# An attention and feed-forward kernel whose engines each follow one written-out order of steps

## The chip, the cores and the metric

The kernel runs on 8 cores of one Trainium2 chip. Every core takes 512 of the 4096 rows (four tiles of 128 rows, t = 0 to 3), the context of its batch and a copy of all weights; the cores never speak to each other. Each core has five engines that run their own instruction streams side by side and meet only at semaphores: TensorE (PE; PEld is its weight load), VectorE (DVE), ScalarE (ACT), GpSimd (POOL), and SyncE (SP), which here only issues DMAs. The metric is device time in microseconds (us) of the slowest core, as a median of runs.

## The reference

Layer norms without weights, two cross attentions and two feed-forward parts, all with a residual. In short:

```python
x = x + xattn0(layernorm(x), ctx, Wq, Wkv, Wo)        # 16 heads of 32, softmax over 154 context rows, then @ Wo.T
h = square(relu(layernorm(x) @ W_fc.T)); y = h @ W_proj.T   # 512 -> 2048 -> 512
x = x + spikes(y) / 5       # five steps: mem = 0.9 * mem + y - reset, count how often mem > 1
x = x + xattn1(layernorm(x), ctx, ctx, Wq, bq, Wk, bk, Wv, bv)   # one head of 512, softmax(q @ k.T) @ v
x = x + (layernorm(x) @ CB.T) * (SCB / 127) + bias
```

## The kernel before

**Arithmetic.** A product of full precision is three matmuls: each operand is split in a high part (a cast, by ACT) and a low part (the rest, by DVE for what lies in PSUM, by POOL for weights), and `split_matmul` (lines 93 to 95) adds hi times hi, hi times lo and lo times hi. So nearly every product has the chain PE, ACT (hi), DVE (lo), PE. Names ending in `_hi` and `_lo` are such pairs.

**Stages of a core.** (1) Norm "a" of the four tiles: DVE statistics (L620, L625), POOL 1/std (L379, L382), DVE apply (L633), PE transposes (L896), ACT and DVE split (L484, L638). (2) First attention: 16 score tiles s = 4 g + t (g is a group of four heads; PE L981, six matmuls each), each followed by DVE's maximum (L702), ACT's exponents (L527), DVE's reciprocal (L745) and POOL's normalising (L417, L418). Score tiles have two slots in PSUM, so tile s waits for the exponents of s - 2. Between them PE computes the queries of the next group (`q_part`), turns the probabilities (`transpose_probs`, L992, copied out by DVE L710) and multiplies by the values (L1002, L1005), then the output product into `psum_rows`. (3) Norm "b"; the second attention's keys, values and folded weights (L1030, L1041, L1054) are put in between. (4) Feed-forward: for each of 16 slices f, `hidden(f)` (12 matmuls of 512 columns) then ACT relu (L577), DVE square (L814), ACT hi (L583), DVE lo (L646), and `project(f, t)` for four tiles. (5) Tail: DVE's spike counting in ten instructions a tile (L832), norm "c", scores, softmax and values of the second attention, norm "d", the last linear (L93 to L95 with `cb`), `finish` (L874) and the stores (SP L363).

**What sets the order.** Each engine executes its instructions in the order written. For stages 1 to 4 this order comes from loops over a step counter s common to all engines (`for s in range(STEPS + DRAIN)`), with small tables (`Q_PARTS`, `PT_AT`, `PV_AT`, `WEIGHTS_AT`) that say which extra step goes to which s. The tail has four written lists, `TAIL_PE`, `TAIL_ACT`, `TAIL_DVE` and `TAIL_POOL`. `TAIL_PE` holds `keep_busy` steps: L1201 multiplies ones by ones into a bank that nobody reads, 14 matmuls in all. `warm` (L902) does the same 16 times at the start.

**The queue of transfers.** All DMAs are issued by SP in one order: rows of x, then the first weights, and 44 weight blocks through a ring of seven buffers `raw`, a buffer being reused when POOL has made its low part. SP stores tile 0, 1, 2, 3 in that order, each after `out_ready[t]` (L361 to L363); the fourth in two halves.

Of the kernel before, what the change touches and what calls it, by code (L numbers as in the profile page):

```python
# [13 lines left out]
P = 128  # L14
# [37 lines left out]
for _f in range(NF):  # L52
# [9 lines left out]
TAIL_PE = [("project", 0, 0, 8), ("project", 1, 0, 8), ("project", 2, 0, 6), ("turn_c", 0), ("project", 3, 0, 1),  # L62
           ("project", 2, 6, 8), ("project", 3, 1, 3), ("scores", 0), ("project", 3, 3, 5), ("turn_c", 1),
           ("project", 3, 5, 8), ("turn_p", 0), ("scores", 1), ("keep_busy", 4), ("turn_c", 2), ("values", 0), ("keep_busy", 2), ("turn_p", 1),
           ("keep_busy", 4), ("scores", 2), ("keep_busy", 4), ("turn_c", 3), ("values", 1), ("turn_p", 2), ("scores", 3), ("turn_d", 0), ("values", 2),
           ("turn_p", 3), ("linear", 0), ("turn_d", 1), ("values", 3), ("turn_d", 2), ("linear", 1), ("turn_d", 3),
           ("linear", 2), ("linear", 3)]
TAIL_ACT = [("turn_c", 0), ("softmax", 0), ("turn_c", 1), ("turn_p", 0), ("turn_c", 2), ("softmax", 1), ("turn_p", 1),
            ("softmax", 2), ("turn_c", 3), ("turn_p", 2), ("turn_d", 0), ("softmax", 3), ("turn_p", 3), ("turn_d", 1),
            ("turn_d", 2), ("turn_d", 3)]  # L70
TAIL_DVE = [("neurons", 0, 0), ("neurons", 0, 1), ("neurons", 0, 2), ("stats_c", 0), ("neurons", 1, 0), ("apply_c", 0),
            ("neurons", 1, 1), ("neurons", 1, 2), ("turn_c", 0), ("stats_c", 1), ("neurons", 2, 0), ("apply_c", 1),
            ("neurons", 2, 1), ("softmax", 0), ("neurons", 2, 2), ("turn_c", 1), ("stats_c", 2), ("neurons", 3, 0),
            ("apply_c", 2), ("turn_p", 0), ("neurons", 3, 1), ("softmax", 1), ("neurons", 3, 2), ("turn_c", 2),
            ("stats_c", 3), ("middle", 0), ("turn_p", 1), ("apply_c", 3), ("softmax", 2), ("stats_d", 0),
            ("turn_c", 3), ("middle", 1), ("apply_d", 0), ("turn_p", 2), ("softmax", 3), ("stats_d", 1), ("turn_d", 0),
            ("middle", 2), ("apply_d", 1), ("turn_p", 3), ("stats_d", 2), ("apply_d", 2), ("turn_d", 1), ("middle", 3),
            ("stats_d", 3), ("turn_d", 2), ("apply_d", 3), ("finish", 0), ("finish", 1), ("turn_d", 3), ("finish", 2),
            ("finish", 3)]
# [59 lines left out]
def cross_attention_ffn_twice(nc, ctx, dram, out):  # L139
# [159 lines left out]
    def blocks_at(s):  # L299

        return [(g, b) for g in range(NG) for b in range(NB) if T * g + PT_AT[b] == s]

    def values_group(s):

        return next((g for g in range(NG) if T * g + PV_AT == s), None)

# [61 lines left out]
    def _(pool):  # L368
# [30 lines left out]
        for t in range(T):  # L399
            inverse_std("a", t)  # L400
# [837 lines left out]
```

## Time and profile before

| what | value |
|---|---|
| median of 3 runs | 219.88 us (219.64 to 220.22) |
| the profiled execution | 219.22 us |
| its span on the slowest core (core 1) | 217.7 us |
| spans of the eight cores | 215.5 to 217.7 us |
| mean granted TensorE clock | 1.000 on cores 0, 2, 5; 0.992 on the others |
| busy of the span, core 1 | PE 92%, PE weight load 72%, DVE 61%, POOL 51%, ACT 41% |
| bytes moved | 17.97 MB |

The span goes from the first to the last instruction of a core; the execution's own time has 1.5 us around it. The busy shares are means over five stages that have different limits, so the rows further down are taken stage by stage. A matmul's end is modelled from its start, so two matmuls can overlap in the busy time, and the start-to-start distance is the better price of one.

### The profile page before, as it was taken

The numbers are of one execution on the slowest core, as the hardware profiler recorded it, in microseconds if no ns is written. First come the engines' busy times: TensorE is split into PE (matmuls) and PEld (weight loads), VectorE is DVE, ScalarE is ACT, GpSimd is POOL, SyncE is SP. The second block draws the span as 40 slices with busy tenths as digits, with TensorE's granted clock in tenths as the row PEclk, the third lists the DMA queues.
The fourth block names the chain that finished last, engine by engine and source line by source line (L and its number), as shares of the span: only waits on it lengthen the run. The fifth ranks groups of instructions, "written<-read, shape, count | busy, mean of one in ns | idle before, by whom it ended". The sixth has DMA issues, their size and how long they took to land.

```text
span 217.7 us, 3864 instructions; the slowest of 8 cores (215.5 to 217.7 us)
## 1 busy us (share of the span) xinstructions
PE 201.0 (92%) x1084; PEld 156.4 (72%) x1084; DVE 132.7 (61%) x252; ACT 90.1 (41%) x252; POOL 111.0 (51%) x133
## 2 busy tenths in 40 slices
PE   7579996997999997999999999999999999999785
PEld 7467564373838756888888888887788888887564
DVE  3693567367874249827754553337657787978752
ACT  2346788667543011655754544454460012222210
POOL 2543559945456003489876774449956111114450
PEclk9999999699999999999999999999999999999999
DMA  6997013308501100036575655530000000000022
GB/s 132 263 317 190 2 48 98 99 0 217 218 3 40 58 0 3 0 88 155 178 160 148 148 145 125 164 98 2 3 0 0 0 3 0 2 2 3 0 96 96
DMA packets 11172, 17.97 MB, mean 83 GB/s; under 512 B 1296, under 2 KB 4240, under 8 KB 11024
## 3 DMA queue, kind: packets, MB, share of 16 engines
q1 hardware_dynamic: 11152, 17.73, 30.0%
q8 instruction: 9, 0.15, 0.3%
q14 instruction: 11, 0.09, 0.1%
HBM read 16.68 MB, written 1.05 MB: 81 GB/s over the span
## 4 chain that ended last, share of the span: by engine, by line
PE 75%; DVE 9%; issue 6%; ACT 3%; POOL 3%; DMA 3%; SPq 0%; DVEq 0%; POOLq 0%; ACTq 0%
PE psum_rows L93 10%; PE psum_rows L94 10%; PE psum_rows L95 10%; PE psum_q L93 6%; PE psum_q L95 5%; PE psum_q L94 5%; PE psum_o L93 4%; PE psum_o L95 3%; PE psum_o L94 3%; PE psum_rows L981 3%; DMA x_rows<-x 3%; ACT exps L527 2%; PE psum_tr L992 2%; PE psum_o L1002 2%; DVE stats L620 2%
## 5 line engine op out<-in xcount | busy, mean ns | idle before, releaser
L379 POOL TENSOR_SCALAR var_eps<-mean_var 128x1 f32<-128x1 f32 x16 | 3.9, 246 | 49.6 <-DVE mean_var L625 49.6
L527 ACT ACTIVATE exps<-psum_rows,minus_max 128x154 f32<-128x154 f32 x64 | 24.1, 393 | 12.1 <-DVE minus_max L702 11.2
L373 POOL TENSOR_TENSOR fc_lo<-raw,fc_hi 128x512 fp32r<-128x512 f32 x16 | 21.8, 1372 | 10.2 <-ACT fc_hi L480 10.1
L417 POOL TENSOR_TENSOR probs<-exps,inv_sum 128x512 f32<-128x512 f32 x16 | 16.6, 1040 | 17.9 <-DVE inv_sum L745 17.9
L93 PE MATMUL psum_rows<-pr_hi,h_hi 128*128 128x512 f32 x64 | 25.2, 394 | 0.0
L94 PE MATMUL psum_rows<-pr_lo,h_hi 128*128 128x512 f32 x64 | 25.0, 391 | 0.0
L95 PE MATMUL psum_rows<-pr_hi,h_lo 128*128 128x512 f32 x64 | 24.9, 390 | 0.0
L373 POOL TENSOR_TENSOR pr_lo<-raw,pr_hi 128x512 fp32r<-128x512 f32 x16 | 21.5, 1348 | 6.5 <-ACT pr_hi L480 6.5
L646 DVE TENSOR_TENSOR h_lo<-hidden_rows,h_hi 128x512 fp32r<-128x512 f32 x16 | 15.0, 936 | 14.1 <-ACT h_hi L583 14.1
L702 DVE TENSOR_REDUCE minus_max<-psum_rows 128x4 f32<-128x616 f32 x16 | 12.7, 797 | 10.1 <-PE psum_rows L981 9.7
L710 DVE COPY pt<-psum_tr 128x512 f32<-128x512 f32 (+1 forms) x20 | 13.0, 683 | 6.9 <-PE psum_tr L992 6.9
L832 DVE SCALAR_TENSOR_TENSOR x_rows<-psum_rows,x_rows 128x256 f32<-128x256 f32 x40 | 14.1, 417 | 3.5 <-PE psum_rows L95 3.3
L594 ACT CAST xt_hi<-psum_tr 128x512 fp32r<-128x512 f32 x8 | 4.7, 586 | 26.3 <-PE psum_tr L1150 26.3
L583 ACT CAST h_hi<-hidden_rows 128x512 fp32r<-128x512 f32 x16 | 9.9, 621 | 12.1 <-DVE hidden_rows L814 12.1
L95 PEld LDWEIGHTS psum_rows<-pr_hi,h_lo 128*128 128x128 f32 x64 | 12.0, 188 | 2.6
L93 PEld LDWEIGHTS psum_rows<-pr_hi,h_hi 128*128 128x128 f32 x64 | 12.0, 188 | 2.6
L93 PE MATMUL psum_o<-xt_hi,fc_hi 128*128 128x512 f32 (+1 forms) x36 | 13.5, 375 | 0.4 <-DVE hidden_rows L814 0.4
L94 PEld LDWEIGHTS psum_rows<-pr_lo,h_hi 128*128 128x128 f32 x64 | 12.0, 188 | 2.5
L93 PE MATMUL psum_q<-xt_hi,fc_hi 128*128 128x512 f32 (+1 forms) x36 | 13.4, 372 | 0.2 <-DVE hidden_rows L814 0.2
L814 DVE SCALAR_TENSOR_TENSOR hidden_rows<-psum_o,hidden_rows 128x512 f32<-128x512 f32 x8 | 5.5, 688 | 12.9 <-ACT hidden_rows L577 12.9
L94 PE MATMUL psum_q<-xt_lo,fc_hi 128*128 128x512 f32 (+1 forms) x36 | 13.3, 370 | 0.0
L95 PE MATMUL psum_o<-xt_hi,fc_lo 128*128 128x512 f32 (+1 forms) x36 | 13.3, 370 | 0.0
(184 smaller groups left out, 525.0 us busy)
## 6 DMA issues: line engine op xcount, KB each, us to landing
raw<-weights SPq DMA_DIRECT2D x44, 256.0 KB, 2.9
x_rows<-x SPq DMA_DIRECT2D x4, 256.0 KB, 4.2
wv_sb<-wv SPq DMA_DIRECT2D x2, 512.0 KB, 8.0
wq_sb<-wq SPq DMA_DIRECT2D x1, 1024.0 KB, 9.5
out<-x_rows SPq DMA_DIRECT2D x3, 256.0 KB, 2.1
wk_sb<-wk SPq DMA_DIRECT2D x1, 512.0 KB, 5.4
wk_sb<-wk SPq DMA_DIRECT2D x1, 384.0 KB, 7.8
bv_rows<-bv SPq DMA_DIRECT2D x1, 256.0 KB, 6.6
```

The source lines that it names most:

```text
L93: nc.tensor.matmul(out, stat[0], mov[0], start=start, stop=False)
L94: nc.tensor.matmul(out, stat[0], mov[1], start=False, stop=False)
L95: return nc.tensor.matmul(out, stat[1], mov[0], start=False, stop=stop)
L373: nc.gpsimd.tensor_tensor(lo, raw[:, j % RAW_RING], hi.bitcast(F32), ALU.subtract).then_inc(w_lo_done, 1)
L417: nc.gpsimd.tensor_tensor(first, tile[:, :, 0:P], scale.to_broadcast([P, GH, P]), ALU.mult)
L527: ins = nc.scalar.activation(exps[:, s % 2, h * CTX:(h + 1) * CTX], score_slot(s)[:, h // 2, (h % 2) * CTX:(h % 2 + 1) * CTX], ACT.Exp, bi ...
L583: nc.scalar.copy(h_hi[:, f % HELD], hidden_rows[:, f % 3]).then_inc(h_hi_done, 1)
L646: nc.vector.tensor_tensor(to, source, hi.bitcast(F32), ALU.subtract).then_inc(done, 1)
L702: nc.vector.tensor_reduce(minus_max[:, s], score_slot(s).rearrange("p a (h c) -> p a h c", h=2), AX_X, ALU.max, negate=True).then_inc(max_ ...
L710: nc.vector.tensor_copy(pt[0:SIZE[b], (NB * g + b) % PT_RING], bank(turn)[0:SIZE[b]]).then_inc(tr_done, 1)
L832: nc.vector.scalar_tensor_tensor(out=x_rows[:, t, cols], in0=psum_rows[:, t, cols], scalar=thresholds[n], in1=x_rows[:, t, cols], op0=ALU. ...
L981: mm = nc.tensor.matmul(score_slot(s)[:, two], q[half, g % 2, rows], k[half, g].rearrange("p a n -> p (a n)"), start=(step == 0), stop=(st ...
```

## The change

The step counter is gone. Every helper that a loop called now works on the smallest piece (`keys(part, i)`, `hidden(f, k, half)`, `project(f, t)`, `out` of one tile and one group, `neurons(t, n)` for one threshold, `inv` apart from the softmax), and four lists, `ORDER_PE`, `ORDER_ACT`, `ORDER_DVE` and `ORDER_POOL`, name every piece once, over the whole kernel. Pieces carry the waits that the old order had made needless. The `keep_busy` steps don't stand in the list any more; the 16 of `warm` do. SP's program and all arithmetic are the same. `COPIED_BY_ACT` is empty, so the new semaphore `pt_by_act` is never used.

```diff
-DRAIN = 5
-Q_PARTS = [((), (0,), (1, 2), (3,))] + [((0,), (1, 2), (3,), ())] * (NG - 2)
-PT_AT = (5, 6, 6, 7, 7)
-PV_AT = 8
-           ("project", 3, 5, 8), ("turn_p", 0), ("scores", 1), ("keep_busy", 4), ("turn_c", 2), ("values", 0), ("keep_busy", 2), ("turn_p", 1),
...
+ORDER_PE = [("warm", 12), ("turn", "a", 0), ("warm", 2), ("turn", "a", 1), ("warm", 2), ("keys", 0), ("turn", "a", 2),
...
+    ("turn_probs", 0, 4), ("scores", 9), ("q", 3, 3), ("scores", 10), ("turn_probs", 1, 0), ("values_of", 0),
...
+ORDER_DVE = [("stats", "a", 0), ("moments", "a", 0), ("stats", "a", 1), ("moments", "a", 1), ("stats", "a", 2),
+    ("stats", "a", 3), ("apply", "a", 0), ("moments", "a", 2), ("apply", "a", 1), ("moments", "a", 3),
...
 TURNS = [("a", t) for t in range(T)]
-for _s in range(STEPS + DRAIN):
-    TURNS += [("p", g, b) for g in range(NG) for b in range(NB) if T * g + PT_AT[b] == _s]
+TURNS += [("p", g, b) for g in range(NG) for b in range(NB)]
 TURNS += [("b", t) for t in range(T)]
...
+    def evicted(turn):
+        if turn in COPIED_BY_ACT:
+            return pt_by_act, COPIED_BY_ACT.index(turn) + 1
+        return tr_done, DVE_TURNS.index(turn) + 1
...
+        def queries_hi(g):
+            if g >= 2:
+                act.wait_ge(s_filled, T * (g - 1))
+            product_hi(q_filled, g + 2, q_hi[:, g % 2], psum_q[:], q_hi_done)
...
+        def finish(t, i=0):
+            cols = out_parts(t)[i]
             dve.wait_ge(biased, t + 1)
-            for i, cols in enumerate(out_parts(t)):
-                dve.wait_ge(f_filled, t + i + 1)
...
+            dve.wait_ge(f_filled, t + i + 1)
...
-        for s in range(STEPS + DRAIN):
-            g, t = divmod(s, T)
-            if s < STEPS:
-                scores(s)
...
-        def hidden(f, rows=slice(0, ROWS)):
+        def hidden(f, k, half=None):
...
+            if k == 0:
+                if f >= 2:
+                    pe.wait_ge(sq_done, f - 1)
+                else:
+                    pe.wait_ge(m_lo_done, 2 - f)
+                weight_ready(pe, "fc", f)
+                pe.wait_ge(*evicted(("b", 1 if half == 0 else 3)))
...
         def project(f, t):
-            rows, slot = slice(t * P, (t + 1) * P), f % HELD
...
             pe.wait_ge(h_lo_done, f + 1)
             weight_ready(pe, "pr", f)
-            for t in range(T):
-                mm = project(f, t)
-            mm.then_inc(proj_done, 1)
...
+            if f == 0:
+                pe.wait_ge(x1_done, t + 1)
...
+        for kind, *which in ORDER_PE:
+            parts[kind](*which)
```

**DVE at the start.** Before, the statistics of a tile (BN_STATS, BN_AGGR) and the normalising of an earlier one (`xn`) take turns as the rows of x land:

```order
L620 BN_STATS stats<-x_rows 128x6
L625 BN_AGGR mean_var<-stats 128x2
L633 TENSOR_SCALAR xn<-x_rows,mean_var,rstd 128x512
L620 BN_STATS stats<-x_rows 128x6
L625 BN_AGGR mean_var<-stats 128x2
```

Of the change, at the same place on DVE, where the first row is tile 1:

```order
L658 BN_STATS stats<-x_rows 128x6
L663 BN_AGGR mean_var<-stats 128x2
L658 BN_STATS stats<-x_rows 128x6 x2
L671 TENSOR_SCALAR xn<-x_rows,mean_var,rstd 128x512
L663 BN_AGGR mean_var<-stats 128x2
```

The statistics of tiles 2 and 3 (the "x2") have moved ahead of the normalising of tile 0.

**PE in the first attention.** Before, score tile 8 (`k0` times `q`, three rows), one part of the last queries, then the product of group 0 with the values (`v_sb`, `v_rest`); `ident,probs` are turned probabilities:

```order
L992 MATMUL psum_tr<-ident,probs 104x128 x4
L981 MATMUL psum_rows<-k0_hi,q_hi 128x308 x2
L981 MATMUL psum_rows<-k0_lo,q_hi 128x308 x2
L981 MATMUL psum_rows<-k0_hi,q_lo 128x308 x2
L93 MATMUL psum_q<-xt_hi,wq_hi 128x512
L94 MATMUL psum_q<-xt_lo,wq_hi 128x512
L95 MATMUL psum_q<-xt_hi,wq_lo 128x512
L1002 MATMUL psum_o<-pt,v_sb 32x512 x4
L1005 MATMUL psum_o<-pt,v_rest 128x512
```

Of the change, on PE up to the same product with the values (the score tile here is number 10, the queries are their last part):

```order
L171 MATMUL psum_q<-xt_hi,wq_hi 128x512
L172 MATMUL psum_q<-xt_lo,wq_hi 128x512
L173 MATMUL psum_q<-xt_hi,wq_lo 128x512
L959 MATMUL psum_rows<-k0_hi,q_hi 128x308 x2
L959 MATMUL psum_rows<-k0_lo,q_hi 128x308 x2
L959 MATMUL psum_rows<-k0_hi,q_lo 128x308 x2
L971 MATMUL psum_tr<-ident,probs 128x128 x4
L981 MATMUL psum_o<-pt,v_sb 32x512 x4
L984 MATMUL psum_o<-pt,v_rest 128x512
```

All queries of the last group and score tiles 9 and 10 have moved ahead of the first product with the values.

**DVE at the end.** Before, `finish` runs tile by tile (two whole tiles, the low part of the last turned tile, then tile 2 and the two halves of tile 3):

```order
L874 SCALAR_TENSOR_TENSOR x_rows<-x_rows,psum_rows 128x512 x2
L843 TENSOR_TENSOR xt_lo<-psum_tr,xt_hi 128x4x128
L874 SCALAR_TENSOR_TENSOR x_rows<-x_rows,psum_rows 128x512
L874 SCALAR_TENSOR_TENSOR x_rows<-x_rows,psum_rows 128x256
L874 SCALAR_TENSOR_TENSOR x_rows<-x_rows,psum_q 128x256
```

Of the change, the last rows of DVE; the list names them tiles 2 and 1, half of tile 3, tile 0, other half of tile 3:

```order
L820 TENSOR_TENSOR xt_lo<-psum_tr,xt_hi 128x4x128
L849 SCALAR_TENSOR_TENSOR x_rows<-x_rows,psum_rows 128x512 x2
L849 SCALAR_TENSOR_TENSOR x_rows<-x_rows,psum_rows 128x256
L849 SCALAR_TENSOR_TENSOR x_rows<-x_rows,psum_rows 128x512
L849 SCALAR_TENSOR_TENSOR x_rows<-x_rows,psum_q 128x256
```

All five `finish` pieces have moved behind the last low part, and tile 0 has moved from the first place to the fourth, while SP still waits for tile 0 first.

## Rows read from the trace of the kernel before

**Rows 1.** The page of core 1: its first line and the engines' busy time.
```profile
span 217.7 us, 3864 instructions; the slowest of 8 cores (215.5 to 217.7 us)
PE 201.0 (92%) x1084; PEld 156.4 (72%) x1084; DVE 132.7 (61%) x252; ACT 90.1 (41%) x252; POOL 111.0 (51%) x133
```

**Rows 2.** Busy time by stretch, core 1; the first row names the columns.
```profile
core 1: us, PE busy (x) PEld busy (x) DVE busy (x) ACT busy (x) POOL busy (x), PEclk, DMA share, GB/s
19.70:60.00 40.30, 36.97 (x220) 23.08 (x218) 25.29 (x52) 28.76 (x125) 25.93 (x34) 0.96 0.34 99
60.00:96.75 36.75, 34.52 (x202) 25.51 (x201) 20.62 (x40) 10.78 (x28) 14.64 (x21) 1.00 0.08 23
96.75:158.27 61.52, 61.25 (x264) 49.41 (x265) 32.36 (x39) 31.53 (x56) 45.38 (x34) 1.00 0.47 121
182.60:214.90 32.30, 29.43 (x188) 25.11 (x186) 24.83 (x53) 6.36 (x16) 9.70 (x16) 1.00 0.07 25
...
38.31:44.00 5.69, 5.69 (x25) 2.20 (x25) 1.74 (x4) 3.54 (x15) 5.18 (x7) 0.70 0.38 95
```

**Rows 3.** The chain of waits of 36 to 44 us: start, duration, what.
```profile
36.66 0.62 ACT q_hi L491
...
37.37 0.70 DVE q_lo L646
```

**Rows 4.** PE in order of time, 34 to 48 us: start, duration, idle before.
```profile
38.31 0.41 PE L981 MATMUL psum_rows<-k_hi,q_hi 64*128 64x308 f32 x2 [1.97 <-DVE q_lo L646]
...
38.94 0.79 PE L93 MATMUL psum_q<-xt_hi,wq_hi 128*128 128x512 f32 x1
...
40.51 1.92 PE L1002 MATMUL psum_o<-pt,v_sb 128*32 128x512 f32 x8
```

**Rows 5.** PE in order of time in the feed-forward, two neighbours.
```profile
108.17 0.40 PE L94 MATMUL psum_o<-xt_lo,fc_hi 128*128 128x512 f32 x1
108.41 0.40 PE L95 MATMUL psum_o<-xt_hi,fc_lo 128*128 128x512 f32 x1
```

**Rows 6.** Spans and mean granted clock of one other core.
```profile
core 2: 215.5 us, clock 1.000
```

**Rows 7.** DVE and ACT in order of time, the first 9 us.
```profile
6.06 0.55 DVE L633 TENSOR_SCALAR xn<-x_rows,mean_var,rstd 128x512 f32<-128x512 f32 x1 [0.32 <-POOL rstd L382]
...
7.59 0.69 DVE L620 BATCH_NORM_STATS2 stats<-x_rows 128x6 f32<-128x512 f32 x1 [0.98 <-DMA x_rows<-x]
...
8.96 0.69 DVE L620 BATCH_NORM_STATS2 stats<-x_rows 128x6 f32<-128x512 f32 x1
...
9.08 0.62 ACT L480 CAST wq_hi<-raw 128x512 fp32r<-128x512 f32 x1 [1.02 <-DMA raw<-weights]
```

**Rows 8.** The filler line L1201, and PE in order of time around one filler.
```profile
L1201 PE MATMUL psum_tr<-ones x28: 272/275/311, 184.6 to 191.6; 128*128 128x128 f32 x28
...
190.81 1.09 PE L1201 MATMUL psum_tr<-ones 128*128 128x128 f32 x8
191.73 0.60 PE L1150 MATMUL psum_tr<-ident,xn 128*128 128x128 f32 x4
```

**Rows 9.** PE in order of time near the end: two turns of norm "d".
```profile
204.40 0.63 PE L1150 MATMUL psum_tr<-ident,xd 128*128 128x128 f32 x4 [1.54 <-DVE xt_lo L843]
208.86 0.63 PE L1150 MATMUL psum_tr<-ident,xd 128*128 128x128 f32 x4 [1.05 <-DVE xd L633]
```

**Rows 10.** Last `finish`, its store; issue of x loads; landing of x loads, of stores.
```profile
215.18 0.42 DVE L874 SCALAR_TENSOR_TENSOR x_rows<-x_rows,psum_q 128x256 f32<-128x256 f32 x1 [0.97 <-PE psum_q L95]
215.68 0.33 SPq L363 DMA_DIRECT2D out<-x_rows  x1
...
1.05 1.80 SPq L331 DMA_DIRECT2D x_rows<-x  x4
...
DMA to landing us min/median/max: 2.7/4.2/5.6
...
DMA to landing us min/median/max: 1.7/2.0/2.1
```

More of the change, by code:

```diff
@@ L297, in score_slot, with copied @@
         return psum_rows[:, 2 * (s % 2):2 * (s % 2) + 2, 0:2 * CTX]
[L299 to L305, printed above, removed]
+    def evicted(turn):
+        if turn in COPIED_BY_ACT:
+            return pt_by_act, COPIED_BY_ACT.index(turn) + 1
+        return tr_done, DVE_TURNS.index(turn) + 1
+    def copied(engine, g):
+        for b in range(NB):
+            engine.wait_ge(*evicted(("p", g, b)))
     def tile_of_keys(b):
@@ L491, in product_hi, with keys_hi @@
             nc.scalar.copy(to, source).then_inc(done, 1)
-        def keys_hi(part):
+        def keys_hi(part, two):
             act.wait_ge(k_filled, part + 1)
@@ L810, in residual_times_steps, with square @@
             nc.vector.tensor_scalar(x_rows[:, t], x_rows[:, t], float(LIF_STEPS), None, ALU.mult).then_inc(x1_scaled, 1)
-        for f in range(NF):
+        def square(f):
             dve.wait_ge(relu_done, f + 1)
@@ new lines, in _ @@
+        parts = {"stats": statistics, "moments": norm_moments,
+                 "apply": lambda n, t: norm_apply(n, t, xd if n == "d" else xn), "rows_lo": lambda n, t: rows_lo((n, t), t),
+                 "keys_lo": keys_lo, "first_q_lo": first_queries_lo, "q_lo": queries_lo, "max": maxima, "inv": reciprocal,
+                 "pt": probs_copy, "rests": values_of_rests, "o_lo": outputs_lo, "keys1": keys1, "bv_x5": bv_times_steps,
+                 "values1": values1, "residual1": residual1, "m_lo": folded_lo, "square": square, "h_lo": hidden_lo,
+                 "query_bias": query_bias_step, "x1_x5": residual_times_steps, "neurons": neurons,
+                 "turn_c": lambda t: turn_rows("c", t), "softmax": softmax, "turn_p": turn_p, "inv1": reciprocal1,
+                 "middle": middle, "turn_d": lambda t: turn_rows("d", t), "finish": finish}
@@ L884, in _ @@
+        for kind, *which in ORDER_DVE:
+            parts[kind](*which)
     @block.tensor
@@ L1185, in values_out, with linear @@
             mm.then_inc(o1_filled, 1)
-        def linear(t):
+        def linear(t, i=0):
             pe.wait_ge(turn_lo_done["d"], t + 1)
@@ L1201, in keep_busy @@
                 nc.tensor.matmul(psum_turn["d"][:, 0:P], ones[:], ones[:], start=True, stop=True)
-        parts = {"keep_busy": keep_busy, "project": project_held, "turn_c": lambda t: turn_rows("c", t, xn), "scores": scores1, "turn_p": turn_p,
-                 "values": values_out, "turn_d": lambda t: turn_rows("d", t, xd), "linear": linear}
-        for kind, t, *pieces in TAIL_PE:
-            parts[kind](t, *pieces)
+        parts = {"warm": warm, "turn": transpose_rows, "keys": keys, "first": first_product, "q": q_part,
+                 "values_first": values_of_first, "values_rests": values_of_rests, "scores": scores, "turn_probs": transpose_probs,
+                 "values_of": values, "out": output_product, "keys1": keys1, "values1": values1, "folded": folded,
+                 "hidden": hidden, "keep_busy": keep_busy, "project": project, "turn_c": lambda t: turn_rows("c", t, xn),
+                 "scores1": scores1, "turn_p": turn_p, "values": values_out, "turn_d": lambda t: turn_rows("d", t, xd),
+                 "linear": linear}
+        for kind, *which in ORDER_PE:
+            parts[kind](*which)
 def kernel(**inputs):
```

561 lines of the change are left out of this document (234 added, 327 removed), and 3 rows, old and new, of the table ORDER_DVE.

## The prediction

> **What bounds the kernel now.** I read the page's engine line first [rows 1]: PE is busy 201.0 of 217.7 us, nobody else comes near (DVE 132.7). The busy time by stretch comes next, because the stages have different limits [rows 2]. Where four stretches end: score tiles and their softmax to 60.00 us, the rest of the first attention and norm "b" to 96.75, the feed-forward to 158.27, and the tail, of which 182.60 to 214.90 comes after the last projection. The reader is to see that PE has 61.25 of 61.52 us in the feed-forward: nothing is to be had there. It is idle 40.30 - 36.97 = 3.3 us in the first stretch, 36.75 - 34.52 = 2.2 us in the second, and 32.30 - 29.43 = 2.9 us in the last. The first stretch has also lost clock: granted 0.96, and 0.70 in the 5.69 us from 38.31. Between the two levels of 1.2 and 2.4 GHz a mean of 0.70 is mostly time at the lower one, after a wait.
>
> The order of waits there is in the chain and in PE's timeline [rows 3, 4]. ACT makes q_hi at 36.66, behind the exponents of tile 6 and a weight cast; DVE makes q_lo at 37.37; PE sat idle 1.97 us before score tile 8 at 38.31. Then three matmuls of a query part take 40.51 - 38.94 = 1.57 us, where neighbours in the feed-forward start every 0.24 us [rows 5], so 0.7 for three. That is what the lower level costs: 2.2 times.
>
> **The change, part by part.** All sums are against the profiled execution: span 217.7 us, 219.22 in all. The median is 219.88, so 0.66 is added at the end.
>
> *A, the start.* DVE's statistics of tiles 2 and 3 now stand ahead of the normalising of tile 0. That ran at 6.06; the rows of tile 2 ended a wait only at 7.59 and tile 3's statistics started at 8.96 in the old order [rows 7]. In the new one they follow each other: 7.59 + 2 x 0.69, so tile 0 is normalised near 9.0 instead of 6.06, 2.9 us late. Its turn, ACT's high part and DVE's low part follow, so by my walk the first query product slides by about 0.7 us and the first score tile by 2.5. ACT too now queues more weight casts early, each behind a landing (the first ended a wait at 9.08). But PE doesn't stand: the keys of groups 1 to 3 have been moved in front of the first scores. With them in the hole, the same list of PE work is done some 0.5 us late. Bounds 0 and +2.5; I take +0.5, because the first score tiles' softmax has PE's second query product and first parts beside it.
>
> *B, score tiles.* Walking the new lists by hand with the durations of the rows, PE's next piece nearly always has its inputs: the last parts of queries 2 stand one score tile earlier, so their q_lo comes before tile 8 is due; the first product with the values comes after score tile 10 and waits for nobody. That takes away the 3.3 us idle and the clock loss behind it, 0.30 x 5.69 = 1.7: -5.0 together. The ends are -5.0 and 0. What is late next is ACT, at 28.76 of 40.30 us, DVE 25.29 and POOL 25.93 [rows 2]; compressed into 35 us ACT stands at 82%, tight but below PE. Weight casts stand ahead of the first exponents and POOL's low parts 2 to 5 ahead of its first normalising, so work has moved to where these engines waited. SP's loads of the second attention wait for the last query part. That piece comes earlier, and its loads with it, beside no other load. A core whose clock did not fall, core 2, has a span of 215.5 [rows 6]; its 2.2 us less is another size of the same term.
>
> *C, to the feed-forward.* The output product is cut into 16 pieces (tile, group) that fill the waits for the last groups, and the first hidden slices are started on the rows that are split first. 2.2 us are idle there; I take all, -2.2. Ends -2.2 and 0.
>
> *D, feed-forward.* Hidden and project pieces are mixed singly. Idle is 0.27 us, I take -0.3. If a mixed piece stood too close behind its square, each of the slices 2 to 15 could wait; 0.2 us for each would be +2.8, the other end. The shortest distance I find in the list is three pieces, 9 x 0.24 = 2.1 us, against four in the old list's last slices, which waited for next to nothing.
>
> *E, the tail.* 28 filler records [rows 8] are gone; eight of them occupy 191.73 - 190.81 = 0.92 us, so all 3.2, less what only covered a wait. In the old order two turns of norm "d" waited 1.54 and 1.05 us [rows 9], since the last product with the values stood behind the first linear. It now stands ahead of it, which lets DVE's chain to tile 3 start sooner. I find new waits of some 2.9 us on the softmax chain, where the fillers stood, against 2.9 idle now plus about 1.4 that the overlap of busy spans hides. So -3.1 - 1.4 = -4.5. Ends: -6.1 (fillers and all idle time) and 0 (the waits come back where fillers were). Projections of tile 0 end later relative to the last slice than before, but DVE, 24.83 of 32.30 busy, has more of its spike counting under PE's projections than before.
>
> *F, the end.* `finish` of tile 0 is now DVE's last but one, and SP waits for tile 0 before any store. Last `finish` starts at 215.18, its store issues at 215.68 and the span ends at 217.7 [rows 10]. In the new order five stores issue one after another from about the last `finish`; the four loads of x issued in 1.80 us, 0.45 each, so the last of five leaves about 1.5 us later than now. Landing takes 1.7 to 2.1 for stores now; loads of this size issued together took up to 5.6 [rows 10]. Ends: +1.2 (issue alone) and +1.2 + 3.5 = +4.7; I take +1.5, near the issue row, as stores have the queues for themselves.
>
> Sum: +0.5 - 5.0 - 2.2 - 0.3 - 4.5 + 1.5 = -10.0. Span 207.7, execution 209.2, on the median 209.9 us. The added waits (score tile 1 and the second queries for the fourth tile's split, `project(0, t)` for the residual) are met by pieces that stand ahead of them, at nothing; uncovered, the first costs part of A's upper end.
>
> How full is PE? By its busy time it idles 8% [rows 1]. But weight loads fill 72% of the span, and only 49.41 of 61.52 us (80%) where PE never waits [rows 2], so by that count 1 - 72 / 80 = 10% is idle, 22 us. The Trainium skill (Perfetto Trace Analysis, section Identifying the Most-Contended Engine) says that matmul busy time misleads on headroom and weight-load busy time should be used. The trace agrees that they differ, but the long matmuls in four-byte arithmetic load few weights for their time, and the 6.06 us ahead of the first normalised tile [rows 7] and the 217.7 - 214.9 = 2.8 us behind the last matmul can't be had. By the one count the sum would be -10, by the other 22 - 9 = 13 us, which is R1's size.
>
> **The rivals.**
>
> *R1, more is recovered.* Busy spans overlap, so real idle time is longer than 3.3 + 2.2 + 2.9, and a list that saturates PE takes it back. For it: my walk found hardly a wait in B and C. Against: latencies that a walk rounds off. With -6.5 for B, -3.7 for C and -6.1 for E, the last by its own end and the others 1.5 us beyond theirs: +0.5 - 6.5 - 3.7 - 0.3 - 6.1 + 1.5 = -14.6, 205.3 us.
>
> *R2, waits come back.* Each engine's stream is rigid; one late piece holds everything behind it. For it: five engines at 60 to 82% in B with one piece of slack. Against: the old order had the same rigidity. If each of 14 score tiles waits 0.35 us, B is 0: 214.9 us.
>
> *R3, slower, the fillers held the clock.* In the tail softmax waits now are idle where ones were multiplied, at 184 to 191 us. The place is PE from the third turn of norm "c" on; if the granted clock falls there, a microsecond of matmuls costs 2.2 instead of 1 (rows 4, 5). The gain of 10.0 is gone when 10.0 / 1.2 = 8.3 us of the 29.43 - 3.2 = 26 us of matmuls in the tail run low. With 12 us, +14.4: 224.3 us. For it: the fall at 38 us came right after an idle of 1.97 us. Against: the 2.9 us of waits I expect come in pieces below 1.5, and the old tail waited 1.54 and 1.05 with the clock at 1.00. The Trainium skill (TensorE: Matmul & The Clock Gate, section What's actually happening) says that the throttled state is the default and activity releases it, which would make fillers worth their time; by that rule alone the time is R3's, and the fall at 38 us agrees with it.
>
> *R4, nothing.* DVE paces the tail and score tiles: gains of PE turn into waits for it, within 0.3% of before. Against: DVE at 25 of 40 and 25 of 32 us.
>
> **How the numbers follow.** Forecast 209.9 with its own range 207 to 213: chance 0.55. R1 0.13, R2 0.17, R3 0.09, R4 0.06. The range from R1's far side to R2's: 204 to 217; outside are R3, R4 and a little of R1. A measurement of this kernel tells 0.3% (0.7 us) from no change. Faster: 0.55 + 0.13 + 0.17 = 0.85; the same: 0.05 of R4's; slower: R3's 0.09 and the rest of R4's, 0.10.
>
> **What would show it.** In the changed profile: the first `xn` of DVE near 9 us (A); no idle of PE over 0.5 us and clock 1.00 between score tiles, 16 tiles over by about 56 us (B); first hidden slices over near 90 (C); the same 0.24 us pace for 61 us (D); the last linear ending 29 to 31 us after the last projection, clock 1.00 (E); five stores issued within 2.5 us at the very end (F). I am wrong if PEclk shows digits below 9 in the last fifth, if DVE's or ACT's stream has PE waiting in every score tile, or if the first score tile comes later than 18.5 us.

## The result: slower by 1.2%, where -4.5% was forecast

| | before | after | forecast |
|---|---|---|---|
| median, us | 220.05 (219.64 to 220.44, 4 runs) | 222.66 (222.27 to 223.13, 4 runs) | 209.9 (204 to 217) |
| ratio | 1 | 1.012, 95% interval 1.0092 to 1.0148 | 0.955 |
| span of the profiled execution, us | 217.7 | 220.7 | 207.7 |

The prediction was wrong, in its sign too. A few of the executions below, of the kernel before too, ran with a lower clock on a whole die (up to 240 us); they are in no ratio and in no median of runs 6, 8 and 11 or of before beside them. Here are the page of the changed kernel (core 5, the slowest) and its cores. The row PEclk has 40 slices of 5.5 us each:

```profile
span 220.7 us, 3940 instructions; the slowest of 8 cores (219.1 to 220.7 us)
...
PE 208.1 (94%) x1056; PEld 165.2 (75%) x1056; DVE 130.9 (59%) x252; ACT 88.8 (40%) x252; POOL 111.8 (51%) x133
...
PE   7399999999999999999999999999999879999991
...
PEclk9769999999999999999999999999999965555898
...
core 5: 220.7 us, clock 0.920
```

PE has 28 instructions fewer than in [rows 1] and is busy 7 us longer. That is no contradiction: its clock is 0.920 in the mean, against 0.992 on core 1 of before and 1.000 on its core 2 [rows 6]. The PEclk row shows where: five slices at 6 and 5, the first of them from 176.6 us on. This is what the prediction had named as the sign that it is wrong ("digits below 9 in the last fifth"). PE's own row reads 8 and 7 in two slices near 171 and 177 us and 9 in all behind them up to the last, and would hide it.

Busy time by stretch of the same core; the columns are those of [rows 2]:

```profile
8.00:16.00 8.00, 6.42 (x35) 6.42 (x36) 6.47 (x11) 3.58 (x7) 4.71 (x7) 0.59 1.04 328
16.00:100.00 84.00, 83.99 (x506) 61.30 (x505) 57.31 (x107) 51.48 (x179) 49.83 (x59) 1.00 0.34 90
100.00:170.00 70.00, 69.86 (x306) 56.40 (x305) 36.34 (x63) 23.23 (x42) 42.17 (x34) 1.00 0.30 80
170.00:175.00 5.00, 5.00 (x29) 4.04 (x28) 4.90 (x14) 1.60 (x3) 0.79 (x2) 1.00 0.00 0
175.00:180.00 5.00, 2.81 (x18) 2.48 (x18) 4.92 (x11) 1.52 (x5) 1.26 (x1) 0.84 0.01 2
180.00:205.00 25.00, 24.55 (x86) 21.03 (x86) 13.49 (x32) 4.71 (x13) 7.17 (x12) 0.50 0.00 1
```

From 16 to 170 us the change does all that was hoped: PE has no idle time from 16 to 100 us, where [rows 2] had 3.3 + 2.2. In 175 to 180 it stands still for 2.2 us, and for the 25 us after that it is granted 0.50, the level of 1.2 GHz, although it is recorded as busy for 24.55 of them. PE in order of time tells what it waited for:

```profile
172.96 0.39 PE L173 MATMUL psum_rows<-pr_hi,h_lo 128*128 128x512 f32 x1
173.26 0.63 PE L1072 MATMUL psum_tr<-ident,xn 128*128 128x128 f32 x4
...
175.22 0.28 PE L1087 MATMUL psum_q<-bqk_hi,ones_r 128*128 128x154 f32 x1
175.34 0.27 PE L1088 MATMUL psum_q<-bqk_lo,ones_r 128*128 128x154 f32 x1
177.52 0.63 PE L1072 MATMUL psum_tr<-ident,xn 128*128 128x128 f32 x4 [1.91 <-DVE xt_lo L820]
178.43 0.68 PE L1094 MATMUL psum_o<-ident,probs 128*77 128x128 f32 x2 [0.28 <-ACT probs L638]
...
181.38 0.41 PE L1087 MATMUL psum_q<-bqk_hi,ones_r 128*128 128x154 f32 x1
181.60 0.41 PE L1088 MATMUL psum_q<-bqk_lo,ones_r 128*128 128x154 f32 x1
...
215.92 0.28 PE L173 MATMUL psum_q<-cb_hi,xt_lo 128*128 128x256 f32 x1
```

The third turn of norm "c" waits 1.91 us for xt_lo. In the old order fillers stood ahead of this turn. These are rows of PE of before, core 1: the last projection, the fillers, the third turn, and the last matmul:

```profile
182.62 0.39 PE L95 MATMUL psum_rows<-pr_hi,h_lo 128*128 128x512 f32 x1
...
184.59 1.09 PE L1201 MATMUL psum_tr<-ones 128*128 128x128 f32 x8
185.52 0.60 PE L1150 MATMUL psum_tr<-ident,xn 128*128 128x128 f32 x4
...
214.80 0.28 PE L95 MATMUL psum_q<-cb_hi,xt_lo 128*128 128x256 f32 x1
```

The same pair of small matmuls (L1087, L1088) starts 0.12 us apart before that wait and 0.22 us behind it: a small matmul behind the wait costs nearly twice as much.

From these rows the whole difference can be told in three terms. (1) Up to the last projection: its last matmul starts at 172.96, before at 182.62: -9.7 us. (2) The tail, from there to the last matmul: 215.92 - 172.96 = 43.0 against 214.80 - 182.62 = 32.2 us: +10.8. (3) The end, from the last matmul's start to the span's: 4.8 against 2.9 us: +1.9. The sum is +3.0, the 220.7 - 217.7 of the spans.

The line between (1) and (2) doesn't cut the same work in both kernels. In the new list one turn of norm "c" and the first score product stand behind the last projection, in the old one ahead of it. By the rows above they take 2.2 us (from 173.26 to 175.34 + 0.12). With the same work on both sides of the line, (1) is about -7.5 us and (2) about +8.6.

### The profile page after: what moved, and what is told of

It reads as the page before. It is cut to its first block, busy times and chain, and to the rows that moved or that the text cites. A ratio compares the mean times of both kernels' runs of the same rounds, so it can differ in the third digit from the quotient of the medians.

```text
span 220.7 us, 3940 instructions; the slowest of 8 cores (219.1 to 220.7 us)
## 1 busy us (share of the span) xinstructions
PE 208.1 (94%) x1056; PEld 165.2 (75%) x1056; DVE 130.9 (59%) x252; ACT 88.8 (40%) x252; POOL 111.8 (51%) x133
## 3 DMA queue, kind: packets, MB, share of 16 engines
HBM read 16.68 MB, written 1.05 MB: 80 GB/s over the span
## 4 chain that ended last, share of the span: by engine, by line
PE 84%; DVE 5%; issue 5%; DMA 3%; ACT 0%; SPq 0%; DVEq 0%; ACTq 0%
PE psum_rows L171 10%; PE psum_rows L172 9%; PE psum_rows L173 9%; PE psum_q L171 7%; PE psum_q L173 6%; PE psum_q L172 6%; PE psum_rows L959 4%; PE psum_tr L971 4%; PE psum_o L171 3%; PE psum_o L172 3%; PE psum_o L173 3%; DVE x_rows L803 3%; DMA x_rows<-x 3%; PE psum_o L984 2%; PE psum_o L981 2%
## 5 line engine op out<-in xcount | busy, mean ns | idle before, releaser
L455 POOL TENSOR_TENSOR fc_lo<-raw,fc_hi 128x512 fp32r<-128x512 f32 x16 | 22.4, 1404 | 9.5 <-ACT fc_hi L547 9.4
L684 DVE TENSOR_TENSOR h_lo<-hidden_rows,h_hi 128x512 fp32r<-128x512 f32 x16 | 17.3, 1090 | 4.9 <-ACT h_hi L625 4.9
L788 DVE SCALAR_TENSOR_TENSOR hidden_rows<-psum_q,hidden_rows 128x512 f32<-128x512 f32 x8 | 5.5, 690 | 19.6 <-ACT hidden_rows L619 19.6
L602 ACT ACTIVATION_READ_ACCUMULATOR exps<-psum_rows,minus_max 128x1 f32 x64 | 13.5, 211 | 0.0
L172 PE MATMUL psum_o<-xt_lo,fc_hi 128*128 128x512 f32 (+1 forms) x36 | 13.3, 370 | 0.0
```

Source lines behind the costliest of these rows:

```text
L172: nc.tensor.matmul(out, stat[0], mov[1], start=False, stop=False)
L455: nc.gpsimd.tensor_tensor(lo, raw[:, j % RAW_RING], hi.bitcast(F32), ALU.subtract).then_inc(w_lo_done, 1)
L602: ins = nc.scalar.activation(exps[:, s % 2, h * CTX:(h + 1) * CTX], score_slot(s)[:, h // 2, (h % 2) * CTX:(h % 2 + 1) * CTX], ACT.Exp, bi ...
L684: nc.vector.tensor_tensor(to, source, hi.bitcast(F32), ALU.subtract).then_inc(done, 1)
```

## The experiments

Two theories stood at the start. *T*: PE's wait in the tail lets the granted clock fall, and the fillers had covered that wait. *O*, the rival: the order of the other engines in the tail is worse, and the clock is a companion. Later a third came in. *N*: more matmuls late in the kernel hold the clock, wherever they stand. `keep_busy` with n issues n multiplications of ones, each recorded as two matmuls; the expectations count these records. Each batch of four ran on one chip with its own runs of before (medians 220.77, 220.17, 219.68 us); ratios are to those. Before's own medians differ by up to 1.1 us from batch to batch, and so a difference in us across batches is no finer than that.

**1. The fillers put back into the changed order.**

```
-("scores1", 0), ("turn_c", 2), ...
+("scores1", 0), ("keep_busy", 4), ("turn_c", 2), ... ("keep_busy", 2), ("turn_p", 1),
+("keep_busy", 4), ("scores1", 2), ("keep_busy", 4), ("turn_c", 3), ...
```

> The changed order with the 14 multiplications of ones put back between the same neighbours as before (four behind the first scores of the second attention, two ahead of the turn of probabilities 1, four each ahead of scores 2 and of turn c 3). Theory T (PE's wait ahead of the turn of tile 2 lets the granted clock fall to 0.50, and it then stays there through the tail; ones multiplied in that wait hold it): clock 1.00 from 175 to 206 us, the last linear ends some 32 us behind the last projection instead of 43, time 222.7 - 11 = 211 to 213 us. Rival O (the new order of the tail itself makes PE wait, the low clock follows from whatever waits and fillers can't mend it): clock still at 0.50 to 0.60, time 222 to 226 us, the fillers' own 3 us on top.

Measured: 213.83 us, ratio 0.9715 (0.9661 to 0.9768). Giving PE 28 more matmuls makes the kernel 8.8 us faster. That is 0.8 us above what T had said. The wait for xt_lo is 0.98 us now, and the tail's clock is 1.00 on seven of the eight cores. O falls: no other engine's order was touched.

**2. The fillers taken out of the old order.**

```
-("scores", 1), ("keep_busy", 4), ("turn_c", 2), ... ("keep_busy", 4), ("turn_c", 3)
+("scores", 1), ("turn_c", 2), ... ("turn_c", 3)
```

> The kernel before with nothing but its 14 multiplications of ones removed. Theory T: the same fall as in the changed kernel, granted clock 0.50 from about 185 us on, time 226 to 232 us, since the rest of the tail runs at half speed. Rival O (the fillers only cost their 3 us in the old order, whose waits are short): clock stays at 1.00, 217 to 219 us.

Measured: 224.14 us (223.94 to 224.51) beside 220.77 of before (219.73 to 221.46): 3.4 us slower. So the 3.1 us that the forecast took for the fillers would have been a loss in the old order too. T had said 226 to 232 and missed: the clock fell near 190 us instead of 185, and was back between 203 and 207. In this execution one core escaped and is a control: cores 4 and 1 of this program, their span and clock, then PE in 190 to 195 us on each, in the columns of [rows 2]:

```profile
core 4: 221.3 us, clock 0.961
core 1: 215.9 us, clock 1.000
...
190.00:195.00 5.00, 4.80 (x17) 4.01 (x17) 2.98 (x8) 1.09 (x3) 1.34 (x3) 0.50 0.01 2
...
190.00:195.00 5.00, 4.89 (x34) 4.25 (x34) 3.78 (x9) 1.88 (x5) 0.79 (x2) 1.00 0.01 2
```

Nearly the same busy time, 17 matmuls against 34. (Over all five executions the mean clocks say that 15 of 40 cores escaped, but never the slowest one.) On core 4 the clock fell behind waits of PE that are each short:

```profile
185.45 0.63 PE L1150 MATMUL psum_tr<-ident,xn 128*128 128x128 f32 x4 [0.65 <-DVE xn L633]
188.18 0.41 PE L1172 MATMUL psum_o<-ident,probs 128*77 128x128 f32 x2 [0.70 <-ACT probs L603]
188.86 0.31 PE L93 MATMUL psum_q<-m_hi,xt_hi 128*128 128x154 f32 x1 [0.28 <-DVE xt_lo L843]
```

None is as long as the 1.54 us of [rows 9] behind which the clock stayed up. So one wait's length isn't the whole condition. Here the short waits follow each other among small matmuls.

**3. The start alone.** Norm "a" gets before's order on DVE.

```
-("stats", "a", 1), ("moments", "a", 1), ("stats", "a", 2), ("stats", "a", 3), ("apply", "a", 0), ...
+("stats", "a", 1), ("moments", "a", 1), ("apply", "a", 0), ("stats", "a", 2), ...
```

> The changed order with DVE's start as before (tile 0 is normalised ahead of the statistics of tiles 2 and 3, and so on). Theory S (the late start costs PE time through the idle of 3.9 us and the granted clock of 0.54 from 10 to 15 us, and moves all that follows): the first turn at 6.8 us, clock 1.00 up to 20 us, everything to the tail earlier by 1 to 2 us, time 221 us. Rival (the hole is filled by the keys anyway): within 0.3% of 222.7.

Measured: 223.08 us, ratio 1.0109 (1.0073 to 1.0145), no gain; S falls. The clock of 8 to 16 us does rise (to 1.00 on five cores and 0.79 to 0.84 on three, against 0.57 to 0.79 in the changed kernel), so the start is not what costs. What taught most was a core that kept its clock by itself. Core 7 and core 5 of this one execution, 178 to 206 us:

```profile
core 5: 218.7 us, clock 0.934
...
178.00:206.00 28.00, 27.55 (x102) 23.60 (x102) 14.38 (x34) 5.16 (x15) 8.99 (x14) 0.54 0.00 1
...
core 7: 209.5 us, clock 0.996
...
173.47 0.39 PE L173 MATMUL psum_rows<-pr_hi,h_lo 128*128 128x512 f32 x1
...
178.02 0.63 PE L1072 MATMUL psum_tr<-ident,xn 128*128 128x128 f32 x4 [1.91 <-DVE xt_lo L820]
...
204.89 0.28 PE L173 MATMUL psum_q<-cb_hi,xt_lo 128*128 128x256 f32 x1
...
178.00:206.00 28.00, 26.01 (x158) 21.90 (x158) 20.41 (x48) 7.32 (x19) 10.31 (x15) 1.00 0.01 4
```

Core 7 waits the same 1.91 us and does 158 matmuls in the time in which core 5 does 102. Its span, 209.5, is within 2 us of the forecast's 207.7. The fall is therefore likely after this wait, not certain. In the profiled executions of the changed kernel and of runs 3, 4, 7 and 9, which all have this wait, it came on 37 of 40 cores; by the mean clocks of all executions of the changed kernel and of runs 3, 4 and 9, 16 of 176 cores escaped. But the time of the kernel is that of its slowest core, and with eight cores one that falls is enough.

**4. The end alone.**

```
-("apply","d",3), ("turn_d",3), ("finish",2), ("finish",1), ("finish",3), ("finish",0), ("finish",3,1)]
+("apply","d",3), ("finish",0), ("finish",1), ("turn_d",3), ("finish",2), ("finish",3), ("finish",3,1)]
```

> The changed order with the five finish pieces in the order of the tiles, the first two ahead of the last low part, as before. Theory F (five stores leave one after another only when tile 0 is finished as the last but one): the span ends 2.8 us behind the last matmul instead of 4.5, time 222.7 - 1.7 = 221.0. Rival (the last store's landing sets the end whatever the order): 222.7, no change.

Measured: 221.44 us over 10 runs (220.61 to 222.48), ratio 1.0045 (1.002 to 1.007): 1.2 us below the changed kernel's 222.66, by medians of different batches; the expectation had 1.7. The span ends 219.9 - 217.04 = 2.9 us behind the start of the last matmul (core 1), as in before, instead of 4.8, which is term F. In the changed kernel five stores stand in one row of SP at the very end; here they are spread over 7 us. The rows of SP, that of the changed kernel first:

```profile
216.00 2.41 SPq L445 DMA_DIRECT2D out<-x_rows  x5
```
```profile
211.11 7.15 SPq L445 DMA_DIRECT2D out<-x_rows  x5
```

**5. Fillers in the one wait only.**

```
+("scores1", 0), ("keep_busy", 8), ("turn_c", 2), ("turn_p", 0), ...
```

> The order after, with 16 matmuls of ones (eight calls of keep_busy) in one place only: ahead of the third turn of norm c, where the trace of after shows PE waiting 1.91 us for xt_lo. Theory T (this one wait lets the granted clock fall, the two shorter ones behind it do not): the tail stays at clock 1.00, the fillers take 16 times 0.11 = 1.8 us, all inside the wait, and the time is that of the run with 14 fillers in four places, about 213 to 214 us. Rival W (it is the sum of the short waits after it that matters too): the clock still falls, only later, near the wait of the second P turn, and the time lies between, 216 to 220 us. Rival N (fillers help by their number, not by the place): 16 matmuls are fewer than 28, so most of the 9 us gain is lost, above 219 us.

Measured: 211.47 us (211.07 to 211.76), ratio 0.9584 (0.9542 to 0.9627): better than with all 14, and better than the 213 to 214 us expected. Sixteen matmuls in one place are worth 11.2 us. PE around them, and its clock in the tail, core 1:

```profile
176.64 1.99 PE L1123 MATMUL psum_tr<-ones 128*128 128x128 f32 x16
178.72 0.63 PE L1072 MATMUL psum_tr<-ident,xn 128*128 128x128 f32 x4
...
176.00:206.00 30.00, 28.72 (x182) 24.42 (x180) 22.69 (x51) 7.60 (x20) 11.76 (x17) 1.00 0.01 2
```

They end where the turn starts: the wait is filled and the turn is not late. W, that the shorter waits behind it matter too, falls: 0.28 and 0.86 us remain and the clock stays.

**6. The 28 filler matmuls between two late projections, where PE never waits.**

```
-("project", 9, 3), ("project", 10, 3), ("turn_c", 0),
+("project", 9, 3), ("keep_busy", 14), ("project", 10, 3), ("turn_c", 0),
```

> The order after, with the same 28 matmuls of ones as in the run with 14 fillers, but between two late pieces of the projection, where PE never waits. They cost 28 times 0.11 = 3.2 us of PE there. Theory T: PE's waits of the tail are as before, the clock falls to its lower level as in after, and the time is after's plus 3.2, 225 to 226.5 us. Rival N (the fillers help because there are more matmuls late in the kernel, wherever they stand): 213 to 217 us.

Measured: 213.41 us (213.20 to 213.60, three runs), ratio 0.9678 (0.9636 to 0.972), where T said 225 to 226.5. The expectation missed by 12 us and N's was met. Before taking N, the wait has to be looked at, core 7:

```profile
180.11 0.63 PE L1072 MATMUL psum_tr<-ident,xn 128*128 128x128 f32 x4 [0.83 <-DVE xt_lo L820]
```

It is 0.83 us, no longer 1.91: while PE multiplied ones, DVE worked off its spike counting and was less late with xt_lo. The experiment had moved two things, the number of matmuls and the wait, so it could tell T from N no more. Two others had to.

**7. The fillers of the three later places without the first.**

```
+("values", 0), ("keep_busy", 2), ("turn_p", 1), ("keep_busy", 4), ("scores1", 2), ("keep_busy", 4), ("turn_c", 3)
```

> The order after, with the fillers of the three later places alone (2 calls ahead of the second P turn, 4 ahead of the third scores, 4 ahead of the last turn of norm c), and none in the wait of 1.91 us for xt_lo. Theory T: the clock falls in or right behind that wait, near 178 to 181 us, as in after, and the 20 matmuls of ones then run at the lower level and cost more than 0.11 us each where they aren't in a wait: 222 to 227 us. Rival W (the later waits decide): the clock stays at 1.00, 213 to 215 us. Between the two, if the clock falls on some cores and recovers sooner: 217 to 221 us.

Measured: 218.71 us over 10 runs, ratio 0.995 (0.991 to 0.9989). Between the two, as was left open for cores that recover sooner; T's own 222 to 227 was too high. The wait of 1.91 us is there, the clock falls, and on all eight cores it is back at 1.00 by 190 us instead of about 205. Core 7:

```profile
190.00:195.00 5.00, 5.00 (x37) 4.30 (x37) 2.91 (x6) 1.34 (x4) 1.64 (x3) 1.00 0.00 0
```

So with fillers behind the fall it is shorter, and the one place ahead of it prevents it.

**8. No filler, but the wait shortened at its source.** In the changed kernel's trace DVE and POOL ahead of the wait read:

```profile
173.89 1.42 DVE L803 SCALAR_TENSOR_TENSOR x_rows<-psum_rows,x_rows 128x256 f32<-128x256 f32 x4
...
175.22 1.56 DVE L671 TENSOR_SCALAR xn<-x_rows,mean_var,rstd 128x512 f32<-128x512 f32 x1
175.23 1.26 POOL L455 TENSOR_TENSOR cb_lo<-raw,cb_hi 128x512 fp32r<-128x512 f32 x1 [0.24 <-ACT cb_hi L547]
176.70 0.68 DVE L820 TENSOR_TENSOR xt_lo<-psum_tr,xt_hi 128x512 fp32r<-128x512 f32 x1
```

This xn takes 1.56 us, elsewhere in the tail 0.53 to 0.55 (one such row of this run's trace below), and POOL's cb_lo runs beside it, from 0.01 us behind its start to 0.3 us before its end. The first row, 1.42 us of neuron pieces, stands ahead too, and half of it can follow. The Trainium skill (SBUF — State Buffer, section Who interferes with whom) says that VectorE in a two-port mode and GpSimd can't use their shared port pair together, and that the later one waits out the other's whole instruction. The trace agrees in size: 1.56 - 0.54 = 1.02 us more, beside a cb_lo of 1.26. It has the same twice more near the start: the xn at 12.05 and 14.09 us take 1.51 and 1.47 us beside POOL's wq_lo at 12.01 and 14.00, and the other nine of the twelve xn take 0.52 to 0.55.

```
 ACT : -("turn_c", 0), ("turn_c", 1), ("w_hi", 42)      +("turn_c", 0), ("w_hi", 42), ("turn_c", 1)
 POOL: -("rstd", "c", 2), ("w_lo", 42)                  +("w_lo", 42), ("rstd", "c", 2)
 DVE : -("neurons", 3, 0), ("neurons", 3, 1), ("apply", "c", 2), ("turn_c", 1), ("softmax", 0)
       +("neurons", 3, 0), ("turn_c", 1), ("apply", "c", 2), ("softmax", 0), ("neurons", 3, 1)
```

> The order after, no filler anywhere, but with PE's wait of 1.91 us shortened at its source. In the trace of after VectorE's xn of 1.56 us at 175.22 (0.54 us elsewhere) lies beside GpSimd's cb_lo (175.23 to 176.49), and two of the four neuron pieces (0.7 us) stand ahead of the xt_lo that PE waits for. Here cb_hi and cb_lo are issued one step earlier, xt_lo stands right behind two neuron pieces, and the other two behind the softmax maximum. Theory T2 (the length of this wait decides, whatever fills or shortens it): the wait becomes 0.3 to 0.8 us, the clock of the tail stays at 1.00, and the time is that of the run with fillers in that place or lower by up to 1.5 us, 210 to 212 us. Rival N (matmuls of ones are what holds the clock): it falls as in after, 221 to 223 us.

Measured: 210.89 us (210.21 to 211.20, four runs), ratio 0.959 (0.953 to 0.9649), T's number without a single filler; N falls. Three things were moved at once (cb_lo away from xn, xt_lo ahead of xn, one neuron piece behind it), so their shares in the shorter wait stay open. DVE and PE, core 7:

```profile
176.14 0.69 DVE L820 TENSOR_TENSOR xt_lo<-psum_tr,xt_hi 128x512 fp32r<-128x512 f32 x1
176.75 0.54 DVE L671 TENSOR_SCALAR xn<-x_rows,mean_var,rstd 128x512 f32<-128x512 f32 x1
...
177.54 0.63 PE L1072 MATMUL psum_tr<-ident,xn 128*128 128x128 f32 x4 [0.47 <-DVE xn L671]
...
176.00:206.00 30.00, 27.30 (x168) 22.97 (x167) 22.36 (x53) 7.35 (x20) 10.76 (x16) 1.00 0.01 4
```

**9. The clean counterpart of 6:** the same 28 matmuls of ones, some 25 us ahead of the wait.

```
-("hidden", 14, 3), ("hidden", 15, 0),
+("hidden", 14, 3), ("keep_busy", 14), ("hidden", 15, 0),
```

> The order after, with 28 matmuls of ones in the middle of the feed-forward, 30 us ahead of the tail, where PE never waits and all that the tail waits for shifts by as much. It mends what the run with fillers between two late projections left open: there PE's wait had shrunk from 1.91 to 0.83 us, because VectorE caught up meanwhile. Here that wait stays 1.91 us. Theory T2: the clock falls as in after, 222.7 + 28 times 0.11 = 225.8 us (225 to 226.5). Rival N (28 more matmuls hold it wherever they stand): 213 to 216 us.

Measured: 225.82 us, ratio 1.028 (1.0214 to 1.0346), the 225.8 that was expected. The wait and the clock behind it, core 7:

```profile
183.03 1.02 PE L1072 MATMUL psum_tr<-ident,xn 128*128 128x128 f32 x4 [1.92 <-DVE xt_lo L820]
...
186.00:210.00 24.00, 23.54 (x83) 20.19 (x83) 12.48 (x30) 4.71 (x13) 6.94 (x11) 0.50 0.00 0
```

The same number of matmuls as in 1 and 6, the opposite result. Runs 5, 6, 8 and 9 together settle it. In their profiled executions, with 0, 0.83 and 0.47 us at this turn the tail's clock stays up on all eight cores; with 1.92 to 1.95 it falls and stays low on six of eight. It does so with no filler (the changed kernel) and with 28 elsewhere (run 9), and it stays up with no filler where the wait is short (run 8). In run 1, with 0.98, one core of eight still dipped, for some 7 us.

**10 to 12. Versions meant to beat both kernels.** First 40 filler matmuls (18 of them in the wait, 22 behind it), with the start and end of 3 and 4 and PE's `keys(0)` behind the third turn of norm "a":

```
+("scores1", 0), ("keep_busy", 9), ("turn_c", 2), ("keep_busy", 1), ("turn_p", 0), ... ("keep_busy", 2), ("turn_p", 1), ("keep_busy", 4), ("scores1", 2), ("keep_busy", 4), ("turn_c", 3)
-("warm", 2), ("keys", 0), ("turn", "a", 2)
+("warm", 2), ("turn", "a", 2), ("keys", 0)
 and the lines of 3 and 4
```

> A version meant to beat both: after, with 9 calls of keep_busy (18 matmuls, 2.1 us) in the wait for xt_lo, then 1, 2, 4 and 4 at the later waits; before's order of VectorE over the first 9 us and of PE's turn ahead of keys; and four of the last five finishes pulled ahead or in order of their tiles. Against the run with 14 fillers (213.8 us): start -0.5 (the clock's first dip near 10 us goes), finish -1.2 as measured alone, the brief dip of core 6 at 179 to 187 us (2.7 us on the slowest core) gone: 210 to 211 us. If the fillers of the first place cost as much as the wait they fill and the dip stays: 212 to 213 us.

Measured: 212.99 us, ratio 0.9648 (0.9592 to 0.9704), no better than the 211.47 of run 5 and at the upper of the two values expected. A reason that fits, and that no run tested: 22 matmuls too many, up to 22 x 0.11 = 2.4 us where they cover nothing. Then the edits of 8, 3 and 4 together:

> The shortened wait without fillers, with before's order of VectorE in the first 9 us and the finishes in the order of their tiles. T2: the time of the shortened wait alone, less 1.2 us for the finishes (as measured alone in after) and 0 to 0.5 us for the start: 209 to 211 us. If both gains are hidden once the tail runs at full clock: the same as the shortened wait alone. If the clock falls: 219 to 222 us.

Measured: 209.59 us (208.94 to 210.72, three runs), ratio 0.9546 (0.9477 to 0.9614), the lowest ratio of all. And the edits of 5, 3 and 4 together:

> The eight fillers in the one wait, with the same two edits of start and end. T2: 211.5 less 1.2 less 0 to 0.5 us: 209.8 to 210.3 us. If the edits are hidden: 211.5 us. Against the version without fillers it tells what the fillers cost where they hold the clock: nothing if they lie inside the wait, up to 1.5 us if the shortened wait is gained.

Measured: 210.68 us, ratio 0.9588 (0.9539 to 0.9637). The intervals of runs 5, 8, 11 and 12 overlap, so what the two edits bring at full clock (by ratios 0.4% beside run 8 and nothing beside run 5) and whether fillers or the short wait are better isn't resolved. All four beat before by 4% and the changed kernel by 5%. A dip of the clock at the start is still left on some cores. Cores 0 and 2 of run 11 (the edits of 8, 3 and 4) run the same program; their spans, and 12 to 20 us on each:

```profile
core 0: 205.4 us, clock 1.000
core 2: 208.1 us, clock 0.992
...
12.00:20.00 8.00, 6.71 (x58) 6.18 (x57) 4.68 (x8) 5.70 (x12) 5.83 (x6) 1.00 1.02 254
...
12.00:20.00 8.00, 8.00 (x56) 7.64 (x57) 4.74 (x9) 5.74 (x12) 5.89 (x6) 0.81 1.01 233
```

Core 0 does in 6.71 busy us what takes core 2 all 8.00, and the slower one sets the time.

## Why the prediction was wrong, step by step

*The view of what bounds the kernel* held: PE, up to its last instruction. But the argument counted PE's time in microseconds of today's clock.

*A, the start (+0.5).* The mechanism is there: the first xn runs at 8.90 instead of 6.06 and PE's first turn ends a wait of 3.85 us. It also brought a price the step did not have, granted 0.59 over 8 to 16 us (first row by stretch above). It is hidden nonetheless: with the clock at 0.79 to 1.00 there, run 3 is not faster. The first score tile starts at 18.27, inside the limit of 18.5 that I had set.

*B, C and D (-7.5).* Right in mechanism: no idle time from 16 to 100 us, the 16th score tile at 56.82 (forecast about 56), the feed-forward as full as before. The size of A to D was right too: -7.0 was forecast, and about -7.5 came, the -9.7 up to the last projection less the 2.2 us of work that has moved behind it. How it divides among the four can't be read: the order mixes pieces of all stages, and by the start of the 16th score tile only 2.5 us were gained (56.82 against 59.36 before).

*E, the tail (-4.5).* This is the step that failed, by its price of the fillers; a smaller part of it was off in size alone.

First, the clock: it priced the fillers at what they occupy, 3.1 us to be gained. They held PE's clock. What it said on rival R3 was its mechanism, with the place (the third turn of norm "c") and the right kind of price; it gave it 0.09. The reason was the sentence "the 2.9 us of waits I expect come in pieces below 1.5". The pieces came as 1.91, 0.28 and, on a core at full clock, 0.86 us: 3.05 us, a sum very near, but two thirds of it in one piece, and that piece not on the softmax chain but on xt_lo of norm "c". The prediction has no overlap of DVE's xn with POOL's cb_lo, beside which xn took 1.56 us; by the rows of run 8 that overlap is some 1.0 of the 1.91 us, but no run changed it alone. The price: I took 12 us of matmuls at the low level, +14.4. Measured against the control core 7 of run 3 (tail 204.89 - 173.47 = 31.4 us), the changed kernel's tail of 43.0 costs 11.5 us more.

Second, the size at full clock. That control's tail is 31.4 us against 32.2 of before, but it has the 2.2 us of moved work in it. So E at full clock is about 31.4 - 2.2 - 32.2 = -3.0, where -4.5 was forecast. The fillers' 3.1 us did come out, and the new waits of 3.05 us are about as long as the old ones (1.54 + 1.05 + 0.18 = 2.77). What didn't come is the other 1.4 us, those "that the overlap of busy spans hides". With the clock held the span would have been 217.7 - 7.5 - 3.0 + 1.9 = 209.1 (the control core has 209.5), 1.4 us above the forecast's 207.7. So the rest of the prediction was nearly right, and the one price that it gave the fillers turned its sign.

The Trainium skill's sentence that the prediction weighed (TensorE: Matmul & The Clock Gate, section What's actually happening), that the throttled state is the default and activity releases it, was the better guide: runs 1, 2 and 5 show the fillers worth 8.8, 3.4 and 11.2 us. I had set against it that the old tail had waited 1.54 us at full clock. Run 2 shows why that was weak: with the fillers gone, waits of 0.65, 0.70 and 0.28 us among small matmuls were enough.

*F, the end (+1.5).* Measured +1.9 in the terms above, and 1.2 us of the time came back in run 4. Five stores are issued within 2.41 us, as predicted.

*R1*, *R2* and *R4* (nothing changes) fell; *R3* came.

What stays open: the exact condition for the fall. The same wait of 1.91 us left core 7 of run 3 up and dropped the other seven. Nothing in the rows tells these cores apart ahead of it. The kernel before had shown as much: its wait at 38 us is 1.96 to 2.02 us long on all eight cores, the clock fell behind it on five and stayed at 1.00 on three. In run 9 core 7 waited even 2.12 us among matmuls of 512 columns, at 142 us, and stayed at 1.00.

## What to carry to other kernels

An instruction that computes nothing may be holding the clock; before its time is counted as a gain, ask which wait it covers and what stands behind that wait, and price it at both levels. Here 16 matmuls of ones that take 1.99 us were worth 11.2 us of the changed kernel's time, and shortening the wait they cover was worth as much without them. When a forecast rests on how a sum of waits is divided, work out the longest piece by itself, with what the other engines do at that moment. When times are split at a landmark, ask whether the same work lies on each side of it. And read the PEclk row beside PE's own, which shows a full engine in both cases.

## What the runs showed of the hardware that was not expected

- After the fall the clock stayed at 0.50 for 25 us in which PE was recorded as busy 24.55 us (changed kernel, 180 to 205 us), and for 24 us with 23.54 busy in run 9. With matmuls of ones in that stretch (run 7) it was back by 190 us, on all eight cores.
- Cores running the same program with the same wait part ways: 209.5 against 218.7 to 221.8 us in run 3, 215.9 against 220.7 to 222.6 us in run 2. For a kernel timed by its slowest core a good case on some cores is worth nothing.
- Waits of nearly the same length went either way: 1.96 to 2.02 us at 38 us of before (five of eight cores fell), 1.91 us in the changed kernel's tail (eight of eight), and 0.98 to 0.99 us in run 1 (one of eight).
- A normalising step of 0.54 us on VectorE took 1.56 us beside a subtraction of 1.26 us on GpSimd, and 1.51 and 1.47 us beside two others.
